# Two scaled float16 parts in the last feed-forward stage, and its check behind it

### What is the reference?

```python
def _tlin(x, w, s):
    return jnp.einsum('bsi,oi->bso', x, w) * s
h = jax.nn.silu(_tlin(x, w1_w, w1_s)) * _tlin(x, w2_w, w2_s)     # 256 -> 1024
h = jax.nn.gelu(_tlin(h, h1_w, h1_s), approximate=False)         # 1024 -> 1024
h = jax.nn.gelu(_tlin(h, h2_w, h2_s), approximate=False)         # 1024 -> 1024
return _tlin(h, w3_w, w3_s)                                      # 1024 -> 256
```

### What does the change do?

The stage keeps its products and their order of tiles, but the activations go to TensorE as **two float16 parts**: the first is the value times a power of two (2^10 for x, 2^17 for what follows), rounded to float16, and the second the rounding of what is left. The powers are taken out again in the scales of Silu, Gelu and of the last step (`scaled`, made by VectorE at the start of the stage). For the Gelu tiles ScalarE now takes one Gelu into float32 (`full`) and makes the first part from that by a Copy; VectorE makes the second part in one instruction (`low`); GpSimd's `rest` and VectorE's `mid` are gone. The parts of a tile are waited for one by one.

**Lengths.** Float16 has a narrow range, so the stage now measures the activations: ScalarE squares every tile (`square`), GpSimd sums the squares over the tiles of a layer (`sums`; x and the three layers are four sums), TensorE sums over the partitions (`norm`, two products of one column for each sum; three of the four ahead of the last k of the last product, the fourth behind it), and VectorE tests whether each token's sum lies between 2^8 and 2^31 (`fits`).

**The choice moves.** TensorE counts the flags, those of the weights among them, VectorE makes `general`, and only then, behind the whole stage and the issue of its stores, all engines read it and branch: `in_float32`, the stage in float32, is run in addition where a flag is missing. In `attention` the count (L2056) and `general` (L2087) are gone. The wait for the stores moves behind the branch.

The core of the diff (the float32 form, buffers and arguments that are only passed on are left out):

```diff
...
-                pe.wait_ge(S["e"], N_ALL)
-                pe.wait_ge(S["bits"], len(matrices) + 3)
-                nc.tensor.matmul(ps_s[0:1, 0, 0, 0:1], is_exact[:, :], ones[:, :], start=True, stop=True).then_inc(S["counted"], 1)
...
-                dve.wait_ge(S["counted"], 1)
-                V.tensor_scalar(general[:, :], ps_s[0:1, 0, 0, 0:1], P - 0.5, None, ALU.is_lt).then_inc(S["general"], 1)
-                dve.wait_ge(S["general"], 1)
...
-        def run(exact):
-            parts = 3 if exact else 1
-            form, form_name = (BF16, "bf16") if exact else (F32, "f32")
-            weight = upper_halves if exact else lambda w: w
...
+                        def wait_part(i, p):
+
+                            pe.wait_ge(S["low" if p else "high"], i + 1)
+
+                        def norm(layer):
+
+                            for m in range(OT):
+                                last = nc.tensor.matmul(ps_n[:, layer * OT + m:layer * OT + m + 1], sums[:, layer, m * P:(m + 1) * P],
+                                                        ones[:, :], start=True, stop=True, skip_group_check=True)
+                            last.then_inc(S["norm"], 1)
...
-                            order = low_first if c else range(parts)
-                            for n, p in enumerate(order):
+                            for p in range(2):
...
-                                        last = nc.tensor.matmul(
-                                            ps_h[:, (layer * FC + c) % 3, 0:OWN], weight(w)[:, k, c * P:(c + 1) * P],
-                                            chunk(layer * FC + k)[:, p, :], start=n == 0, stop=n == len(order) - 1,
-                                            skip_group_check=True)
-                                        if n == len(order) - 1:
-                                            last.then_inc(S["prod"], 1)
+                                        pe.wait_ge(S["full"], layer * FC + c - 2)
+                                for k in range(FC):
+                                    for p in range(2):
+                                        wait_part(layer * FC + k, p)
+                                        for c in chunks:
+                                            last = nc.tensor.matmul(
+                                                ps_h[:, (layer * FC + c) % 3, 0:OWN], upper_halves(w)[:, k, c * P:(c + 1) * P],
+                                                chunk(layer * FC + k)[:, p, :], start=k + p == 0, stop=k == FC - 1 and p == 1,
+                                                skip_group_check=True)
+                                            if k == FC - 1 and p == 1:
+                                                last.then_inc(S["prod"], 1)
...
-                            wait_chunk(2 * FC + k)
-                            for m in range(OT):
-                                for p in low_first:
+                            if k == FC - 1:
+                                pe.wait_ge(S["squared"], 1)
+                                pe.wait_ge(S["scales"], 1)
+                                for layer in range(LAYERS):
+                                    pe.wait_ge(S["added"], 1 + layer * (FC - 1))
+                                    norm(layer)
+                            for p in range(2):
+                                wait_part(2 * FC + k, p)
+                                for m in range(OT):
                                     last = nc.tensor.matmul(ps_o[:, m, 0:D], chunk(2 * FC + k)[:, p, m * P:(m + 1) * P],
...
-                                                            stop=k == FC - 1 and p == 0, skip_group_check=True)
-                                if k == FC - 1:
-                                    last.then_inc(S["o"], 1)
+                                                            upper_halves(w3)[:, k, :], start=k + p == 0,
+                                                            stop=k == FC - 1 and p == 1, skip_group_check=True)
+                                    if k == FC - 1 and p == 1:
+                                        last.then_inc(S["o"], 1)
+                        pe.wait_ge(S["added"], 1 + LAYERS * (FC - 1))
+                        norm(LAYERS)
+                        pe.wait_ge(S["fit"], 2)
+                        nc.tensor.matmul(ps_x[0:1, 256:256 + FITS], ones[:, :], fits[:, :], start=True, stop=True,
+                                         skip_group_check=True).then_inc(S["counted"], 1)
 
...
+                        def square(i):
+
+                            if i % FC and i >= 3:
+                                act.wait_ge(S["added"], sums_through(i - 3))
+                            nc.scalar.activation(sums[:, 1 + i // FC, :] if i % FC == 0 else squares[:, i % 3, :], full[:, i % FC, :],
+                                                 ACT.Square, scale=1.0 if i < FC else GLU_SCALE).then_inc(S["squared"], 1)
+
...
-                        nc.scalar.activation(x_part(0), x_chunks, ACT.Copy).then_inc(S["x"], 1)
+                        nc.scalar.activation(xs[:, 0, :, :], x_chunks, ACT.Copy, scale=X_SCALE).then_inc(S["x"], 1)
                         act.preload_act_table_set("silu_and_others")
+                        act.wait_ge(S["x"], 1)
+                        nc.scalar.activation(x_squares[:, :, :], xs[:, 0, :, :], ACT.Square).then_inc(S["squared"], 1)
+                        act.wait_ge(S["scales"], 4)
...
+                                square(c - 1)
...
-                                nc.scalar.activation(full[:, c, :], ps_h[:, i % 3, 0:OWN], ACT.Gelu, scale=scale).then_inc(S["full"], 1)
-                            nc.scalar.activation(chunk(i + FC)[:, 0, :], ps_h[:, i % 3, 0:OWN], ACT.Gelu,
-                                                 scale=scale).then_inc(S["gelu"], 1)
+                            c = i % FC
+                            act.wait_ge(S["low"], i + 1)
+                            act.wait_ge(S["squared"], 1 + i + 1)
+                            nc.scalar.activation(full[:, c, :], ps_h[:, i % 3, 0:OWN], ACT.Gelu,
+                                                 scale=scaled[:, 2 + i // FC, c:c + 1]).then_inc(S["full"], 1)
+                            act.wait_ge(S["full"], i + 1)
+                            nc.scalar.activation(chunk(i + FC)[:, 0, :], full[:, c, :], ACT.Copy, scale=GLU_SCALE).then_inc(S["high"], 1)
+                            square(i + FC)
...
-                            nc.gpsimd.tensor_tensor(rest[:, i % 3, :], full[:, i % FC, :], chunk(i)[:, 0, :],
-                                                    ALU.subtract).then_inc(S["rest"], 1)
...
+                        nc.gpsimd.tensor_tensor(sums[:, 0, :], x_squares[:, 0, :], x_squares[:, 1, :], ALU.add).then_inc(S["added"], 1)
+                        added = 1
+                        for i in range(tiles):
+                            if i % FC == 0:
+                                continue
+                            layer = 1 + i // FC
+                            pool.wait_ge(S["squared"], 1 + i + 1)
+                            pool.wait_ge(S["added"], added)
+                            nc.gpsimd.tensor_tensor(sums[:, layer, :], sums[:, layer, :], squares[:, i % 3, :], ALU.add).then_inc(S["added"], 1)
...
-                                dve.wait_ge(S["high"], i + 1)
+                                V.tensor_tensor(chunk(i)[:, 1, :], full[:, i, :], chunk(i)[:, 0, :], ALU.subtract).then_inc(S["low"], 1)
...
-                                dve.wait_ge(S["full"], i - FC + 1)
-                                dve.wait_ge(S["gelu"], i - FC + 1)
-                            V.tensor_tensor(chunk(i)[:, 1, :], full[:, i % FC, :], chunk(i)[:, 0, :],
-                                            ALU.subtract).then_inc(S["mid"], 1)
-
-                        def low(i):
-                            dve.wait_ge(S["mid"], i + 1)
-                            dve.wait_ge(S["rest"], i + 1)
-                            V.tensor_tensor(chunk(i)[:, 2, :], rest[:, i % 3, :], chunk(i)[:, 1, :],
-                                            ALU.subtract).then_inc(S["low"], 1)
...
-                            V.tensor_tensor(x_part(1), x_chunks, x_part(0), ALU.subtract).then_inc(S["x"], 1)
-                            V.tensor_tensor(x_rest[:, :, :].rearrange("p k (i t) -> p i k t", i=OT), x_chunks, x_part(0),
-                                            ALU.subtract).then_inc(S["x_rest"], 1)
...
-                            V.tensor_tensor(xs[:, 2, :, :], x_rest[:, :, :], xs[:, 1, :, :], ALU.subtract).then_inc(S["x"], 1)
...
+                                V.scalar_tensor_tensor(chunk(i)[:, 1, :], full[:, i % FC, :], GLU_SCALE, chunk(i)[:, 0, :], ALU.mult,
+                                                       ALU.subtract).then_inc(S["low"], 1)
...
+                        V.tensor_scalar(scaled[:, 0, :], sc[:, 0, :], 1.0 / X_SCALE, None, ALU.mult).then_inc(S["scales"], 1)
```

(19 more changed lines are left out.)

210 lines of the change are left out of this document (137 added, 73 removed).

### Where does the old version spend its time?

The page is one execution under the profiler, slowest core; times in us unless marked ns, Lnnn a source line. Parts: engine busy times, 40 slices in busy tenths (PEclk is TensorE's granted clock), DMA queues, the critical chain, the costliest instruction groups (busy, mean ns, idle before and its releaser), DMA issues. The chain is left out here.

```text
span 757.5 us, 16708 instructions; the slowest of 8 cores (749.5 to 757.5 us)
## 1 busy us (share of the span) xinstructions
PE 594.4 (78%) x5984; PEld 355.9 (47%) x5984; DVE 554.7 (73%) x1133; ACT 431.9 (57%) x1174; POOL 284.5 (38%) x298
## 2 busy tenths in 40 slices
PE   5977899999959887996657887877955984374998
PEld 2545578998844332432113342325433222263887
DVE  3976678888845699899898989998746495554733
ACT  1487777777743855665744546662537984423431
POOL 0400011111101198787866878992541000000432
PEclk9979899999989999998987999999755786575999
DMA  8230000000011000000000000000597100000000
GB/s 232 84 85 3 2 4 4 4 4 5 4 27 36 0 0 0 1 0 0 0 2 0 0 1 1 0 1 0 136 334 254 44 1 1 2 0 2 2 1 15
DMA packets 13070, 24.53 MB, mean 32 GB/s; under 512 B 3248, under 2 KB 7984, under 8 KB 12976
## 3 DMA queue, kind: packets, MB, share of 16 engines
q1 hardware_dynamic: 12976, 23.34, 10.3%
HBM read 23.07 MB, written 0.26 MB: 31 GB/s over the span
## 5 line engine op out<-in xcount | busy, mean ns | idle before, releaser
L1154 POOL TENSOR_TENSOR hc<-hh,cb 128x512 f32<-128x512 f32 x126 | 164.3, 1326 | 43.3 <-DVE hh L1300 36.0
L946 PE MATMUL ps_y<-hc,ident 128*128 128x512 f32 x256 | 141.6, 649 | 10.0 <-POOL hc L1154 7.7
L1059 ACT ACTIVATE ps_a<-dt,a_neg 128x512 f32<-128x512 f32 x128 | 88.5, 691 | 56.6 <-DVE hh L1300 54.7
L1300 DVE TENSOR_TENSOR_SCAN hh<-ps_a,bx 128x512 f32<-128x512 f32 x64 | 75.9, 1210 | 9.2 <-ACT ps_a L1059 8.8
L474 POOL TENSOR_TENSOR hf<-og,tc 128x62 f32<-128x62 f32 (+2 forms) x66 | 21.0, 319 | 160.3 <-ACT tc L458 115.1
L946 PEld LDWEIGHTS ps_y<-hc,ident 128*128 128x128 f32 x256 | 46.9, 200 | 67.8 <-POOL hc L1154 49.4
L1300 DVE TENSOR_TENSOR_SCAN hh<-ps_a,state,bx 128x512 f32<-128x512 f32 x64 | 77.6, 1264 | 0.2 <-DVE bx L1267 0.2
L1267 DVE TENSOR_TENSOR bx<-uu,ps_r 128x1536 f32<-128x1536 f32 x31 | 53.7, 1732 | 5.7 <-PE ps_r L855 5.7
L1135 POOL TENSOR_TENSOR bx<-uu,b 128x512 f32<-128x512 f32 x31 | 39.3, 1268 | 29.9 <-ACT b L1051 28.0
L376 PE MATMUL ps_o<-h,wq 128*128 128x32 f16 (+3 forms) x1216 | 48.6, 178 | 0.0
L409 PE MATMUL ps_if<-h,wq 128*128 128x64 f16 (+1 forms) x1024 | 41.0, 194 | 5.3 <-DVE h L504 1.1
(11 more groups left out here) (439 smaller groups left out, 1444.3 us busy)
## 6 DMA issues: line engine op xcount, KB each, us to landing
g_h<-in_h1T SPq DMA_DIRECT2D x1, 4096.0 KB, 25.2
g_h<-in_h2T SPq DMA_DIRECT2D x1, 4096.0 KB, 34.9
w_f<-in_w_f SPq DMA_DIRECT2D x2, 1024.0 KB, 12.1
w_ada<-in_w_ada SPq DMA_DIRECT2D x1, 1536.0 KB, 7.5
xT<-in_xT SPq DMA_DIRECT2D x2, 512.0 KB, 8.5
wx<-in_Wx SPq DMA_DIRECT2D x2, 512.0 KB, 9.8
wh<-in_Wh SPq DMA_DIRECT2D x1, 1024.0 KB, 10.8
w_in<-in_w_in SPq DMA_DIRECT2D x1, 1024.0 KB, 6.9
```

The costliest lines, as they stand in the source:

```text
L946: nc.tensor.matmul(ps_y[:, c, :], ident[:, :], hc[:, c, :], start=False, stop=n == DS - 1, skip_group_check=True).then_inc(S["y"], 1)
L1059: nc.scalar.activation(ps_a[:, i % 2, :], dt[:, j, c, :], ACT.Exp, scale=a_neg[:, c, n:n + 1]).then_inc(S["ab"], 1)
L1154: nc.gpsimd.tensor_tensor(hc[:, c, :], hh[:, r % 2, c, :], cb[:, r % 3, :], ALU.mult).then_inc(S["hc"], 1)
L1300: nc.vector.tensor_tensor_scan(hh[:, r % 2, c, :], ps_a[:, i % 2, :], bx[:, r % 2, c, :], state[:, n, c:c + 1] if j else 0.0, ALU.mult, AL ...
```

### How long did it take before?

| | before |
|---|---|
| time, median of 3 runs | 757.55 us (757.33 to 757.81) |
| span of the profiled execution, slowest core (5) | 757.5 us |
| spans of the 8 cores | 749.5 to 757.5 us |
| last stage, first transpose to last VectorE instruction | 691.43 to 755.38 us |
| busy in the span | PE 594.4, DVE 554.7, ACT 431.9, POOL 284.5 us |

### Faster or slower?

The kernel now needs 2.7% less time.

The changed kernel takes 736.23 us, the median of 4 runs (735.43 to 736.86); the kernel before took 757.44 us in the same series (4 runs, 755.2 to 757.81). The ratio is 0.9731, with a 95% interval of 0.9714 to 0.9749: 2.7% faster. The prediction was 739.3 us, with a range of 735.5 to 743.0.

The account below looks back on a forecast made before the run. The prediction took the last stage to be bound by TensorE's number of products. Its terms: 757.5 - 0.2 - 3.8 - 2.9 - 14.0 - 0.6 + 3.3 = 739.3 us, range 735.5 to 743.0.

Parts of the forecast that it names:

- The base of the sum: Starting time of the sum: slowest core 5's profiled 757.5 us, taken to agree with the median of 757.55 us.
- Part 1: End of attention: the count by TensorE and the writing of `general` are gone, gain 0.2 us (0 to 0.3).
- Part 2: Gap ahead of the stage: reading `general` and the branch move away, gain 3.8 us (3.6 to 3.9).
- Part 3: Gate, 96 products to 64: 1.1 us a tile once the clock is up, gain 2.9 us (1.8 to 3.6).
- the order in which every `low` meets a sum: Worst order in the gate: GpSimd's sums slow every VectorE `low`, gain 1.8 us in place of 2.9.
- Part 4: Two layers, 384 products to 256 at 0.109 us each: gain 14.0 us (13.9 to 14.0).
- mixed formats: Rival: bfloat16 with float16 products run at a float32 entry's rate, 43 us more, 782 us; chance 0.03.
- the float32 form: Rival at the end: a missing flag makes the float32 stage run in addition, about 823 us; chance 0.02.
- pacing by ScalarE: Rival in the layers: ScalarE needs over 1.75 us a tile, costing 3 to 5 us, 743 us; chance 0.03.
- Part 5: Last product, 48 products to 32, less six one-column products and a slower scaling: gain 0.6 us (0.2 to 0.9).
- Part 6: End of the kernel: tests, count, reading and branch make it 5.4 us instead of 2.12, loss 3.3 us (1.0 to 3.8).
- The clock rival: Last stage's clock falls to 0.81 as float16 parts draw what float32 did: 8.2 us more, 747.5 us; chance 0.08.

Follow-up runs that it names:

- experiment 9: The changed kernel, unchanged, run again in another series; stage 51.5 to 52.0 us (52.9 and 52.7 on two cores), ratio 0.9836 to the kernel before.
- experiment 3: The changed kernel with the choice back ahead of the stage, made from the weights' flags alone; stage 53.2 in place of 51.8 us.
- experiments 1 and 2: Changed kernel with each second-part product made twice: stage 69.8 to 70.4 us on five cores; changed kernel with both parts in bfloat16: stage 52.5 to 53.0 us.
- experiment 11: The changed kernel with all eight one-column products behind the last product and four accumulators for the gate; stage 49.5 to 49.9 us.
- experiment 8: The changed kernel with the float32 form left out, flag still read and branched upon; 1.25 to 1.32 us from `general` to the end, against 4.25 to 4.57.
- experiment 12: The changed kernel with four gate accumulators, sums' products behind the last product, and branch hints; stage 46.9 us on four cores, ratio 0.9727 to the kernel before.
- 10: The changed kernel with a hint for the branch from each engine near its list's end; the end stayed at 4.4 to 4.9 us.
- experiment 7: The changed kernel with four gate accumulators and without squares, sums and length tests; gate 8.4 us on cores 0 and 1, 9.6 on core 5.

### Why was the prediction right, and where it missed?

The time came out 3.1 us below the forecast and inside its range, 0.7 us above the lower end. For the stage alone the terms gave 18.0 us, and its median fell by 18.9. The other 2 us or so were in no term: that the range held them as well was luck. And the steps don't all stand.

**The base of the sum** is a step that missed. I took the profiled execution to agree with the median as it is, 757.5 us. But 757.5 was the span of core 5, and the time is longer than the longest span: by 1.60 to 1.73 us in the four runs of after, by about 1.8 in runs of before. The sum is a difference, so the offset cancels against after's 1.65; but the profiled execution of before was then about 1.8 us slower than its median, and the core on which I worked lay on a die at 0.878 to 0.883, while cores 1 to 3 had 0.897 to 0.902. What that core lost to its clock in attention and feed-forward (the float32 products of the latter at 0.81, where after's eight cores all had 1.00) was in my base: the 2 to 3 us ahead of the stage. Whether the change had a part in this, or the runs merely fell so, the experiments can't tell; at equal clock the change is worth 18.7 us (experiment 9), and my sum was 18.2.

**Part 1**, 0.2 us: in after VectorE's last copy of attention starts 0.07 us behind the test of the flags, as before, and nothing follows it. The term stands, too small to be tried.

**Part 2**, -3.8: measured -3.8, the gap is 0.52 us. Right. VectorE's small steps are hidden, as said.

**Part 3**, -2.9: measured -2.5 on core 0 and -4.1 on core 3. Two of its steps missed, in size. The clock was to rise 4.7 us after the first product; it rose 5.9 us after it on core 0 (in the middle of 690.3 to 691.0, whose mean is 0.77) and 2.9 us after it on core 1, in the same program (2.6 to 3.1 on seven of the eight cores), and the gate took 10.64 or 9.57 us. The early rise on the seven goes with the gap that is gone, by experiment 3; I had left the rise as late as it was behind the gap. And the pace: I took 1.1, measured 1.07, which is luck, as it came from the wrong sum. I had the loop through two buffers at 0.94, ScalarE at 1.0, and put 1.1 between ScalarE and the contended VectorE. The loop is the bound, because eight products take 1.06 us from the first start to the release of Silu and not 0.87: (0.48 + 0.49 + 1.06 + hops of 0.1) / 2 = 1.07. ScalarE needs 0.97, as its row said. VectorE's slow `low` came only once, for the last tile, with 0.72 us; the other seven took 0.41, since they fall between GpSimd's sums. The sums on core 0:

```profile
692.42 0.75 POOL L2577 TENSOR_TENSOR g_sums<-g_sums,g_squares 128x256 f32<-128x256 f32 x1 [0.51 <-ACT g_squares L2533]
693.40 0.75 POOL L2577 TENSOR_TENSOR g_sums<-g_sums,g_squares 128x256 f32<-128x256 f32 x1 [0.23 <-ACT g_squares L2533]
```

One ends at 693.17, the next starts at 693.40; `low` runs from 693.15 to 693.56, beside the second for 0.16 us only. The rule of the Trainium skill that I weighed (SBUF — State Buffer, "Who interferes with whom") is not against this, as little overlaps; but the order in which every `low` meets a sum did not come, and its 1.8 us were not the outcome.

**Part 4**, -14.0: measured -14.0, at 0.109 us a product. Right, and experiments 1 and 2 show that the number of products makes it and that the mixed format is free. The rivals of mixed formats, of the float32 form (81 us more) and of pacing by ScalarE are out: ScalarE is busy for 20.6 of 27.9 us and TensorE for all of it.

**Part 5**, -0.6: measured -0.3. The six one-column products took 1.23 us in the chain, I had 1.1, and experiment 11 confirms 1.2. And the sixteen products less brought 1.6 us, not 1.75.

**Part 6**, +3.3: measured +3.2 on core 0. Right in size, since the price was taken from the same jump ahead of the stage. But I read that price as a branch of all engines; experiment 8 splits it into 1.3 and 3.0 us, and the 3.0 hang on the body that is jumped over. The 1.0 us that I had as the lower bound, from the branch behind the LSTM, is no bound of it: without the body the end costs even less.

**The clock rival**, 747.5 us: in after the layers ran at 1.00. In the experiments 0.81 did come up in this stage, but for 9 us at most, and where it can be priced it cost 1.5 us, not 8.2. Its premise, that the operand decides, isn't borne out. The 14 profiled executions have 112 cores; on 50 of them the float32 feed-forward ran at 0.81, and on these 50 and no other the clock was at 0.81 for a time in the last stage, with three bfloat16 parts (cores 4 to 7 of before, 1.3 us at most) as with two bfloat16 or two float16 parts. The rule of the Trainium skill (TensorE: Matmul & The Clock Gate, "Seeing it yourself") agrees with those rows in its level, and with the trace of after not at all.

### What carries over to other kernels?

Where a stage is one unbroken piece of products, count products: the gain is the number taken away times the measured price, in the two layers here to the tenth of a microsecond. A choice moved behind the work doesn't get rid of its jump; the jump's price lies in the body that is passed over, so compare it with the branch of an empty body, and try a hint. A gap ahead of a stage can cost more than its length, if the clock rises later behind it. Where an engine, a buffer loop and another engine have close paces, take the loop's time from the first start to the last end, and not from the spacing in a dense run; and before making a forecast from one profiled execution, see whether its slowest core stood at the others' clock.

### What did the runs show of the hardware that I had not expected?

- The far jump costs 3.0 us at the end of the program (4.3 against 1.3 us), and one packet of some 16 KB on the instruction queue goes with it (41 GB/s for 0.4 us). A hint on each engine took 2.8 us of it away in one kernel (experiment 12 against 11) and nothing in another (10 against after).
- Eight products of 256 columns that start after a wait take 1.06 us until ScalarE may start; in a dense run eight take 0.87.
- The rise of the clock behind the same start of work comes after 2.9 us on one core and 5.9 us on another; it makes 1.1 us of difference in a gate of 10. Behind a gap of 4.4 to 4.8 us it came after 5.1 to 5.8 us (experiment 3, the four cores with the feed-forward at 1.00).
- 0.81 can be the first level after 0.50, for up to 9 us, and then 1.00 follows while TensorE works on without a pause (the layers of 28.2 us in experiment 7). It came on exactly the cores whose last dense stage ahead had run at 0.81, whatever the format of the products.
- A product of one column in float32 (two entries) costs 0.2 us in the middle of TensorE's dense work, 1.23 us for six; behind its last product they are hidden by VectorE's last steps.
